# The last contraction tile of a quantised product in three bf16 parts, and split products in passes by piece

## The chip, the cores and the metric

The kernel runs on all 8 cores of one Trainium2 chip (trn2). Each core computes 128 of the 1024 token rows and no core waits for another. The metric is the device time in microseconds of the slowest core.

## The reference

What is computed, with `ln` a layer norm over the 1024 columns and `fq` the rounding to the integers 0 to 255 with a scale and a zero point:

```python
x = x + fq(ln(x), s1, z1) @ fq(ctx, s2, z2)          # ctx: 1024 x 1024, of this batch
n = ln(x); g = n @ gate.T                            # 8 experts, the best 2 by softmax
x = x + n @ W0.T + b0 + 2.0 * lora0(n, weights(g))   # rank 16 an expert
n = ln(x); e = softmax(n @ ctx.T)
x = x + e @ ctx
n = ln(x)
x = x + n @ W1.T + b1 + lora1(n)
```

## The kernel before

A core holds its 128 rows of `x` as one tile of 128 partitions by 1024 columns (`x_sb`). Every 1024 x 1024 matrix is read whole: `ctx` in 8 row tiles of 512 KB (the last in two halves), then `W0`, `ctx` transposed (`ctxt`) and `W1` in 8 pieces of 512 KB each. A piece `(h, i)` is output half `h` (512 columns) and contraction tiles `2i` and `2i + 1` of 8. All these reads stand in one queue, SyncE's, in the order x, ctx, W0 (with `a0` after its third piece), bb0, ctxt, coef, a1, W1, bb1, b1 (L213 to L234). W1's reads wait for `ffn0_done` 2, since W1 takes W0's place. Instructions of each engine run in the order in which they are written, and semaphores join the engines; the kernel has no scheduler.

**Quantised product (L740 to L800).** ScalarE scales a ctx tile (L604, the last in two halves at L614), VectorE rounds it (L308) and clips it (L311) to bf16 integers in `q2`, and TensorE runs it twice for each half: `column_sums` (L757, all ones on the left, into `aux`) and `rows_product` (L760, `q1_t` on the left, into `acc_a`). `q1_t` is the rounded `ln(x)` transposed (copied at L378). After the last tile ScalarE turns the column sums into zero-point terms (`rows`, L620), VectorE adds both to give x1 (L393, sum of the row beside it) and centres it (L402). Five matmuls that nothing reads follow on TensorE (`keep_busy(5)`, L765), then transposes of the column means of ctx (L809) and of the centred rows (L721).

**Split products.** A float32 product is computed as three fp32r products: both sides are cut in a high part (ScalarE, `w0_high`, `ctxt_high`, `ctx_high`, `w1_high`, and `split_high` for the rows from their transposes in `tp`) and a low part (VectorE, the `..._low` functions, the whole less the high part), and `product` (L727) runs (high, high), (high rows, low matrix), (low rows, high matrix) for one contraction tile after the other. So a piece's first matmul waits for its low part (`linear0`, `scores`, `linear1`). A few pieces aren't split but multiplied as plain float32 with the rows from `raw_rows`: W0's (1, 1) at L836, ctx tiles 1 and 2 at L911, and W1's (0, 0) at L943.

**W0 stage (L849 to L867).** TensorE's order: pieces (0,0), (0,1), (0,2), the gate and low-rank product (L856), (0,3), (1,0), the transpose of the gated low-rank rows `low_s` (L861), (1,1), `lora0(0)` (L847, which ends output half 0), (1,2), transposes of x2's half 0 (L721), (1,3), `lora0(1)`. VectorE finds the two experts between L413 and L430 while ScalarE gives the exponential (L640). x2 is added up by halves at L446, after the bias has been added at L437.

**Scores, values, W1.** `scores(h, k)` goes through ctxt; between them stand the transposes of x2's half 1, the transposes of the exponentials' half 0 after tile 4 of half 1, and the products that bring in the mean (L890, L902). Row maxima are VectorE's (L471), exponentials ScalarE's (L668). Then the value products (L911 and L921), x3 by halves at L523, its transposes, and `linear1` (L936), whose output is written in three parts, each with its own store.

## Time and profile before

| | us |
|---|---|
| median of 3 runs | 93.29 (92.79 to 94.73) |
| profiled execution, its own time | 92.93 |
| span in its trace, slowest core (core 3) | 91.1 |
| spans of the eight cores | 89.6 to 91.1 |
| TensorE busy, of the span | 78.9 |
| VectorE busy | 70.9 |
| ScalarE busy | 59.4 |
| GpSimd busy | 8.0 |

The profile is of one execution, and its rows are of core 3. The profiled execution's own time is 1.8 us more than its span; the rest lies before the first and after the last instruction.

### The profile page before, as it was taken

The numbers are of one execution on the slowest core, as the hardware profiler recorded it, in microseconds if no ns is written. First come the engines' busy times: TensorE is split into PE (matmuls) and PEld (weight loads), VectorE is DVE, ScalarE is ACT, GpSimd is POOL, SyncE is SP. The second block draws the span as 40 slices with busy tenths as digits, with TensorE's granted clock in tenths as the row PEclk, the third lists the DMA queues.
The fourth block names the chain that finished last, engine by engine and source line by source line (L and its number), as shares of the span: only waits on it lengthen the run. The fifth ranks groups of instructions, "written<-read, shape, count | busy, mean of one in ns | idle before, by whom it ended". The sixth has DMA issues, their size and how long they took to land.

```text
span 91.1 us, 1115 instructions; the slowest of 8 cores (89.6 to 91.1 us)
## 1 busy us (share of the span) xinstructions
PE 78.9 (87%) x365; PEld 52.3 (57%) x365; DVE 70.9 (78%) x130; ACT 59.4 (65%) x88; POOL 8.0 (9%) x35
## 2 busy tenths in 40 slices
PE   0159999886888999995999999999998999999970
PEld 0131524322355698453586786845885748898970
DVE  0652899679599965999998699899999556999720
ACT  3302995985989936885749786997407959992000
POOL 6604000003100030000000600000000000003000
PEclk9999999999999999999999999999999999999999
DMA  0899988999999999999999999999830000000041
GB/s 0 255 207 300 320 302 264 354 279 345 277 363 237 316 329 291 288 333 331 307 311 302 331 300 333 333 309 347 338 156 23 0 0 0 0 7 0 0 173 58
DMA packets 6201, 20.55 MB, mean 225 GB/s; under 512 B 819, under 2 KB 1075, under 8 KB 6196
## 3 DMA queue, kind: packets, MB, share of 16 engines
q1 hardware_dynamic: 6192, 20.48, 71.0%
q8 instruction: 3, 0.05, 0.2%
q14 instruction: 2, 0.02, 0.0%
q10 hardware_dynamic: 4, 0.00, 0.0%
HBM read 19.96 MB, written 0.52 MB: 225 GB/s over the span
## 4 chain that ended last, share of the span: by engine, by line
PE 30%; DMA 24%; DVE 21%; SPq 13%; issue 6%; ACT 3%; DVEq 0%; ACTq 0%
DMA w<-w_t 24%; PE acc_a L729 14%; SPq L219 6%; DVE ctx_lo L333 5%; PE acc_b L729 5%; SPq L215 4%; PE tp L721 3%; DVE w_lo L322 2%; PE acc_a L943 2%; PE aux L962 2%; DVE ctxt_lo L328 2%; SPq L217 2%; PE aux L729 2%; DVE t_lo L316 2%; DVE x_sb L515 1%
## 5 line engine op out<-in xcount | busy, mean ns | idle before, releaser
L604 ACT ACTIVATE y<-ctx_raw,small 128x1024 f32<-128x1024 f32 x7 | 8.7, 1238 | 7.1 <-DMA ctx_raw<-ctx 7.1
L328 DVE TENSOR_TENSOR ctxt_lo<-ctxt,ctxt_hi 128x1024 fp32r<-128x1024 f32 x8 | 9.6, 1218 | 0.8 <-ACT ctxt_hi L577 0.8
L577 ACT ACTIVATE ctxt_hi<-ctxt 128x1024 fp32r<-128x1024 f32 x8 | 8.2, 1051 | 1.6 <-DMA ctxt<-ctx_t 1.6
L322 DVE TENSOR_TENSOR w_lo<-w,w_hi 128x1024 fp32r<-128x1024 f32 x7 | 8.4, 1216 | 0.8 <-ACT w_hi L571 0.8
L571 ACT ACTIVATE w_hi<-w 128x1024 fp32r<-128x1024 f32 x7 | 7.3, 1054 | 2.3 <-DMA w<-w_t 2.3
L339 DVE TENSOR_TENSOR w_lo<-w,w_hi 128x1024 fp32r<-128x1024 f32 x7 | 8.3, 1219 | 0.6 <-ACT w_hi L592 0.6
L729 PE MATMUL acc_b<-w_hi,t_hi 128*128 128x512 f32 (+1 forms) x20 | 7.7, 385 | 0.5 <-DVE w_lo L322 0.4
L316 DVE TENSOR_TENSOR t_lo<-tp,t_hi 128x512 fp32r<-128x512 f32 x8 | 5.5, 687 | 2.9 <-ACT t_hi L557 2.9
L333 DVE TENSOR_TENSOR ctx_lo<-ctx_raw,ctx_hi 128x1024 fp32r<-128x1024 f32 x6 | 7.2, 1218 | 0.0
L592 ACT ACTIVATE w_hi<-w 128x1024 fp32r<-128x1024 f32 x7 | 7.2, 1051 | 0.0
L557 ACT ACTIVATE t_hi<-tp 128x512 fp32r<-128x512 f32 x8 | 4.7, 595 | 3.6 <-PE tp L721 3.6
L729 PE MATMUL acc_b<-w_hi,t_lo 128*128 128x512 f32 (+1 forms) x20 | 7.0, 349 | 0.0
L729 PE MATMUL acc_a<-ctxt_hi,t_hi 128*128 128x512 f32 x16 | 6.7, 420 | 0.3 <-DVE ctxt_lo L328 0.2
L729 PE MATMUL acc_b<-w_lo,t_hi 128*128 128x512 f32 (+1 forms) x20 | 6.9, 347 | 0.0
L308 DVE TENSOR_SCALAR q<-y 128x1024 bf16<-128x1024 f32 (+1 forms) x9 | 5.7, 628 | 1.4 <-ACT y L604 1.4
L729 PE MATMUL acc_a<-ctxt_hi,t_lo 128*128 128x512 f32 x16 | 6.3, 393 | 0.0
L729 PE MATMUL acc_a<-ctxt_lo,t_hi 128*128 128x512 f32 x16 | 6.3, 392 | 0.0
L757 PE MATMUL aux<-q,ones 128*128 128x512 bf16 x16 | 4.8, 382 | 1.6 <-DVE q L311 1.6
L748 PE MATMUL acc_b<-bias_row,ones_f 1*128 1x512 f32 x4 | 3.8, 1092 | 2.8 <-DMA bias_row<-b 2.8
L254 POOL TENSOR_SCALAR small<-small 128x1 f32<-128x1 f32 x3 | 1.2, 414 | 55.2 <-ACT rows L701 30.4
L585 ACT ACTIVATE ctx_hi<-ctx_raw 128x1024 fp32r<-128x1024 f32 x6 | 6.0, 1054 | 0.0
L729 PE MATMUL acc_a<-w_hi,t_hi 128*128 128x256 f32 (+1 forms) x14 | 4.8, 346 | 0.0
(196 smaller groups left out, 181.0 us busy)
## 6 DMA issues: line engine op xcount, KB each, us to landing
w<-w_t SPq DMA_DIRECT2D x16, 512.0 KB, 17.4
ctxt<-ctx_t SPq DMA_DIRECT2D x8, 512.0 KB, 21.1
ctx_raw<-ctx SPq DMA_DIRECT2D x7, 512.0 KB, 10.6
bb<-bb_t SPq DMA_DIRECT2D x2, 512.0 KB, 19.9
a<-a_t SPq DMA_DIRECT2D x1, 544.0 KB, 18.8
x_sb<-x SPq DMA_DIRECT2D x1, 512.0 KB, 4.9
ctx_raw<-ctx SPq DMA_DIRECT2D x2, 256.0 KB, 13.9
a<-a_t SPq DMA_DIRECT2D x1, 512.0 KB, 18.9
```

What stands on the lines that cost most here:

```text
L308: return nc.vector.tensor_scalar(dst, v, MAGIC, MAGIC, ALU.add, ALU.subtract)
L316: nc.vector.tensor_tensor(out=lo, in0=bank(g).rearrange("p (k r) -> p k r", k=KH), in1=hi.bitcast(F32), op=ALU.subtract).then_inc(lo_done, 1)
L322: nc.vector.tensor_tensor(out=w0_lo[:, h, pk(i), :], in0=w0[:, h, pk(i), :], in1=w0_hi[:, h, pk(i), :].bitcast(F32), op=ALU.subtract).then ...
L328: nc.vector.tensor_tensor(out=ctxt_lo[:, h, pk(i), :], in0=ctxt[:, h, pk(i), :], in1=ctxt_hi[:, h, pk(i), :].bitcast(F32), op=ALU.subtract ...
L333: nc.vector.tensor_tensor(out=ctx_lo[:, k, :], in0=ctx_raw[:, k, :], in1=ctx_hi[:, k, :].bitcast(F32), op=ALU.subtract).then_inc(ctx_lo_do ...
L339: nc.vector.tensor_tensor(out=w1_lo[:, h, pk(i), :], in0=w1[:, h, pk(i), :], in1=w1_hi[:, h, pk(i), :].bitcast(F32), op=ALU.subtract).then ...
L571: nc.scalar.activation(w0_hi[:, h, pk(i), :], w0[:, h, pk(i), :], ACT.Copy).then_inc(w0_hi_done, 1)
L577: nc.scalar.activation(ctxt_hi[:, h, pk(i), :], ctxt[:, h, pk(i), :], ACT.Copy).then_inc(ctxt_hi_done, 1)
L585: nc.scalar.activation(ctx_hi[:, k, :], ctx_raw[:, k, :], ACT.Copy).then_inc(ctx_hi_done, 1)
L592: nc.scalar.activation(w1_hi[:, h, pk(i), :], w1[:, h, pk(i), :], ACT.Copy).then_inc(w1_hi_done, 1)
L604: nc.scalar.activation(y2[:, k % RING, :], ctx_raw[:, k, :], ACT.Identity, bias=z2_mid, scale=inv_s2, accum_out=y2_sum[:, k:k + 1]).then_i ...
L729: last = nc.tensor.matmul(dst, left[l][:, k, :], right(r, k), start=start and i == 0, stop=stop and i == 2)
```

## The change

1. **Last contraction tile.** GpSimd takes tile 7 of `q1_t` less `z1_mid` in float32 and cuts the result into three bf16 parts (five instructions on 128 x 128, queued ahead of its work on the context means). TensorE runs the three parts against the last tile of `q2` in each half in place of one `rows_product`, and tile 7's columns are no longer summed; `colsum_done` comes with tile 6. `rows_product(6, 1)` stands between the halves.
2. **W0 stage.** From W0's fourth piece on a piece runs in three passes of two contraction tiles (high and high, low rows, low matrix), each with its own wait (`one_pass`). The transpose of `low_s` stands after the first matmul of W0's (1, 1). Both `lora0` matmuls stand before (1, 2). VectorE adds the bias (before at L437) ahead of `w0_low((1, 0))`, and adds up x2's half 0 ahead of `ctx_low(5)`. ScalarE copies `mean_rows` before `w0_high((1, 2))`, and runs `w0_high((1, 3))` before the copy of `low_t`.
3. **Scores.** Passes by piece here too. On VectorE `ctxt_low` (0,1), (0,2), (0,3) stand one place later against the splits of x2. On ScalarE `ctxt_high((0, 1))` comes after x2's first split. The exponentials' first transposes stand after two pieces of half 1 (four tiles) instead of five tiles.
4. **W1 stage.** W1's (0, 0) is split as well, so `w1_high` and `w1_low` run 8 times instead of 7; `linear1` goes by passes (high and high, low matrix, low rows). x3's first transposes stand one contraction tile later. On ScalarE three `w1_high` precede the shift of x3, and the rows' high part precedes their raw copy.

```diff
+            pool.wait_ge(q1_t_ready, 1)
+            own(nc.gpsimd.tensor_scalar(q1_last[:, :], q1_t[:, KT - 1, :], z1_mid, None, ALU.subtract))
+            own(nc.gpsimd.tensor_copy(q1_parts[:, 0, :], q1_last[:, :]))
+            own(nc.gpsimd.tensor_tensor(out=q1_last[:, :], in0=q1_last[:, :], in1=q1_parts[:, 0, :], op=ALU.subtract))
+            own(nc.gpsimd.tensor_copy(q1_parts[:, 1, :], q1_last[:, :]))
+            nc.gpsimd.tensor_tensor(out=q1_parts[:, 2, :], in0=q1_last[:, :], in1=q1_parts[:, 1, :],
+                                    op=ALU.subtract).then_inc(q1_parts_ready, 1)
...
+            pe.wait_ge(q1_parts_ready, 1)
             for h in range(2):
+                if h == 1:
+                    rows_product(KT - 2, 1)
                 pe.wait_ge(q2_ready, KT + h)
-                column_sums(KT - 1, h).then_inc(colsum_done, 1)
-                rows_product(KT - 1, h).then_inc(qmm_done, 1)
+                for i in range(3):
+                    last = nc.tensor.matmul(acc_a[:, h, :], q1_parts[:, i, :], q2[:, KT - 1, cs(h)], start=False, stop=(i == 2))
+                last.then_inc(qmm_done, 1)
...
+            def one_pass(dst, left, right, i, l, r, start=False, stop=False):
+
+                for k in range(i * PK, (i + 1) * PK):
+                    last = nc.tensor.matmul(dst, left[l][:, k, :], right(r, k), start=start and k == i * PK,
+                                            stop=stop and k == (i + 1) * PK - 1)
+                return last
...
-            def scores(h, k):
-                if k % PK == 0:
-                    pe.wait_ge(ctxt_lo_done, ALL.index((h, k // PK)) + 1)
...
+            def scores(h, i):
+                x2_half = ROW_NO["x2", 0 if i < PIECES // 2 else 1]
+                if (h, i) == (0, 0):
                     pe.wait_ge(mean_rows_ready, 2)
-                product(acc_a[:, h, :], split_rows["x2"], ctxt_half(h), k, k == 0, False)
+                pe.wait_ge(hi_done, x2_half + 1)
+                pe.wait_ge(ctxt_hi_done, ALL.index((h, i)) + 1)
+                one_pass(acc_a[:, h, :], split_rows["x2"], ctxt_half(h), i, 0, 0, start=(i == 0))
+                pe.wait_ge(lo_done, x2_half + 1)
+                one_pass(acc_a[:, h, :], split_rows["x2"], ctxt_half(h), i, 1, 0)
+                pe.wait_ge(ctxt_lo_done, ALL.index((h, i)) + 1)
+                one_pass(acc_a[:, h, :], split_rows["x2"], ctxt_half(h), i, 0, 1)
...
-                        if (j, h, k) == (1, 1, 1):
+                        if (j, h, k) == (1, 1, 2):
                             transposes(("x3", 0))
```

TensorE at the end of the quantised product, first before, then changed (`q_54` is `q2`, `ones_82` the ones, `aux` the column sums; `x2` is both halves or two of one group):

```order
L757 MATMUL aux<-q_54,ones_82 128x512 x2
L760 MATMUL acc_a<-q_54,q_t 128x512 x2
L757 MATMUL aux<-q_54,ones_82 128x512
L760 MATMUL acc_a<-q_54,q_t 128x512
L757 MATMUL aux<-q_54,ones_82 128x512
L760 MATMUL acc_a<-q_54,q_t 128x512
L765 MATMUL tp<-q_54,ones_82 128x512 x5
```

```order
L769 MATMUL aux<-q_54,ones_82 128x512 x2
L772 MATMUL acc_a<-q_54,q_t 128x512
L818 MATMUL acc_a<-q_54,q_parts 128x512 x3
L772 MATMUL acc_a<-q_54,q_t 128x512
L818 MATMUL acc_a<-q_54,q_parts 128x512 x3
L777 MATMUL tp<-q_54,ones_82 128x512 x5
```

Two column sums and two products have become six products, and one product of tile 6 has moved between the halves.

TensorE in the W0 stage, from `low_s`'s transpose to the transposes of x2's half 0, before and changed (`w_59` is `w0` unsplit, `bb_76` is `bb0`, `t_hi_69` and `t_lo_70` the rows' parts):

```order
L861 MATMUL aux<-ident,low_s 128x128
L836 MATMUL acc_b<-w_59,x_t 128x512 x2
L847 MATMUL acc_b<-bb_76,low_t 128x512
L729 MATMUL acc_b<-w_hi,t_hi_69 128x512
L729 MATMUL acc_b<-w_lo,t_hi_69 128x512
L729 MATMUL acc_b<-w_hi,t_lo_70 128x512
L729 MATMUL acc_b<-w_hi,t_hi_69 128x512
L729 MATMUL acc_b<-w_lo,t_hi_69 128x512
L729 MATMUL acc_b<-w_hi,t_lo_70 128x512
L721 MATMUL tp<-ident,x_sb 128x128 x4
```

```order
L847 MATMUL acc_b<-w_59,x_t 128x512
L851 MATMUL aux<-ident,low_s 128x128
L847 MATMUL acc_b<-w_59,x_t 128x512
L868 MATMUL acc_b<-bb_76,low_t 128x512
L869 MATMUL acc_b<-bb_76,low_t 128x512
L838 MATMUL acc_b<-w_hi,t_hi_69 128x512 x2
L838 MATMUL acc_b<-w_hi,t_lo_70 128x512 x2
L838 MATMUL acc_b<-w_lo,t_hi_69 128x512 x2
L733 MATMUL tp<-ident,x_sb 128x128 x4
```

The transpose of `low_s` has moved behind one plain float32 matmul, and the second `lora0` matmul has come ahead of (1, 2) from behind (1, 3).

VectorE from W0's last low parts to the split of x2's half 1, before and changed (`t_lo_72`, `t_hi_71` are x2's parts, `w_59` again `w0`):

```order
L322 TENSOR_TENSOR w_lo<-w_59,w_hi 128x1024
L437 TENSOR_TENSOR x_sb<-x_sb,bias 128x1024
L322 TENSOR_TENSOR w_lo<-w_59,w_hi 128x1024
L333 TENSOR_TENSOR ctx_lo<-ctx_raw,ctx_hi 128x1024
L446 SCALAR_TENSOR_TENSOR x_sb,small<-acc_b,small,x_sb 128x512
L328 TENSOR_TENSOR ctxt_lo<-ctxt,ctxt_hi 128x1024 x2
L316 TENSOR_TENSOR t_lo_72<-tp,t_hi_71 128x512
L446 SCALAR_TENSOR_TENSOR x_sb,small<-acc_b,small,x_sb 128x512
L457 TENSOR_SCALAR small<-small 128x1
L458 TENSOR_SCALAR small<-small 128x2
L328 TENSOR_TENSOR ctxt_lo<-ctxt,ctxt_hi 128x1024
L316 TENSOR_TENSOR t_lo_72<-tp,t_hi_71 128x512
```

```order
L333 TENSOR_TENSOR w_lo<-w_59,w_hi 128x1024 x2
L456 SCALAR_TENSOR_TENSOR x_sb,small<-acc_b,small,x_sb 128x512
L344 TENSOR_TENSOR ctx_lo<-ctx_raw,ctx_hi 128x1024
L339 TENSOR_TENSOR ctxt_lo<-ctxt,ctxt_hi 128x1024
L327 TENSOR_TENSOR t_lo_72<-tp,t_hi_71 128x512
L456 SCALAR_TENSOR_TENSOR x_sb,small<-acc_b,small,x_sb 128x512
L467 TENSOR_SCALAR small<-small 128x1
L468 TENSOR_SCALAR small<-small 128x2
L339 TENSOR_TENSOR ctxt_lo<-ctxt,ctxt_hi 128x1024
L327 TENSOR_TENSOR t_lo_72<-tp,t_hi_71 128x512
```

The bias addition has left this stretch (it stands before the low part of (1, 0)), the first half of x2 comes two instructions of 1024 columns earlier, and only two low parts of ctxt stand before the split of x2's half 1 where three stood.

## Rows read from the trace of the kernel before

**Rows 1.** Busy by stretch: length, PE, PEld, DVE, ACT, POOL, PEclk, DMA share, GB/s.

```profile
15.40:20.28 4.88, 4.19 (x26) 1.71 (x26) 3.39 (x7) 3.98 (x7) 0.00 (x0) 1.00 1.04 321
20.28:22.80 2.52, 1.78 (x9) 0.50 (x6) 2.41 (x6) 1.56 (x4) 0.77 (x2) 1.00 0.97 332
46.00:60.00 14.00, 13.72 (x62) 10.24 (x61) 12.37 (x19) 11.32 (x18) 1.41 (x2) 1.00 0.98 315
```

**Rows 2.** Timeline from 21 to 27 us: start, us, engine, line, instruction, [idle before].

```profile
21.49 0.60 PE L757 MATMUL aux<-q,ones 128*128 128x512 bf16 x2 [0.74 <-DVE q L311]
...
22.84 1.45 ACT L620 ACTIVATE rows<-aux,small 128x512 f32<-128x512 f32 x2 [1.00 <-PE aux L757]
...
23.08 0.38 PE L760 MATMUL acc_a<-q,q_t 128*128 128x512 bf16 x1
...
23.29 1.24 PE L765 MATMUL tp<-q,ones 128*128 128x512 bf16 x5
23.73 0.75 DVE L393 SCALAR_TENSOR_TENSOR x_sb<-acc_a,small,rows 128x512 f32<-128x512 f32 x1 [0.93 <-ACT rows L620]
...
25.98 1.09 PE L721 MATMUL tp<-ident,rows 128*128 128x128 f32 x8
```

**Rows 3.** Timeline: three instructions of GpSimd (POOL), and one of VectorE.

```profile
1.67 0.29 POOL L263 CAST ident<-ident 128x128 bf16<-128x128 f32 x1
...
31.91 0.19 POOL L254 TENSOR_SCALAR small<-small 128x1 f32<-128x1 f32 x1 [7.07 <-ACT rows L635]
...
50.02 1.22 DVE L328 TENSOR_TENSOR ctxt_lo<-ctxt,ctxt_hi 128x1024 fp32r<-128x1024 f32 x1
...
50.43 0.86 POOL L254 TENSOR_SCALAR small<-small 128x1 f32<-128x1 f32 x1 [17.66 <-ACT rows L658]
```

**Rows 4.** Timeline from 36 to 46 us, the end of the W0 stage.

```profile
36.91 0.39 PE L729 MATMUL acc_b<-w_hi,t_lo 128*128 128x512 f32 x1
...
37.35 0.33 PE L861 MATMUL aux<-ident,low_s 128*128 128x128 f32 x1
37.52 1.89 PE L836 MATMUL acc_b<-w,x_t 128*128 128x512 f32 x4
...
42.65 0.63 PE L721 MATMUL tp<-ident,x_sb 128*128 128x128 f32 x4 [1.00 <-DVE x_sb L446]
43.04 0.48 PE L729 MATMUL acc_b<-w_hi,t_hi 128*128 128x512 f32 x1
...
44.49 1.02 PE L847 MATMUL acc_b<-bb,low_t 128*128 128x512 f32 x2
45.48 0.47 PE L729 MATMUL acc_a<-ctxt_hi,t_hi 128*128 128x512 f32 x1
```

**Rows 5.** Timeline from 45 to 50 us, scores of half 0.

```profile
45.33 1.06 ACT L577 ACTIVATE ctxt_hi<-ctxt 128x1024 fp32r<-128x1024 f32 x1 [0.47 <-DMA ctxt<-ctx_t]
...
47.58 0.60 ACT L557 ACTIVATE t_hi<-tp 128x512 fp32r<-128x512 f32 x1 [1.19 <-PE tp L721]
...
48.21 0.69 DVE L316 TENSOR_TENSOR t_lo<-tp,t_hi 128x512 fp32r<-128x512 f32 x1 [0.39 <-ACT t_hi L557]
...
49.05 0.47 PE L729 MATMUL acc_a<-ctxt_hi,t_hi 128*128 128x512 f32 x1
```

**Rows 6.** Timeline from 53 to 56 us, exponentials of half 0.

```profile
53.21 0.68 DVE L471 TENSOR_REDUCE small<-acc_a 128x1 f32<-128x512 f32 x1
...
54.85 0.19 ACT L668 ACTIVATION_READ_ACCUMULATOR e_sb<-acc_a,small 128x1 f32 x1
...
55.33 0.50 PE L729 MATMUL acc_a<-ctxt_hi,t_hi 128*128 128x512 f32 x1 [0.17 <-DVE ctxt_lo L328]
```

**Rows 7.** Timeline from 70 to 75 us, TensorE at the start of W1.

```profile
70.76 0.63 PE L721 MATMUL tp<-ident,x_sb 128*128 128x128 f32 x4 [0.46 <-DVE x_sb L523]
...
72.73 1.95 PE L943 MATMUL acc_a<-w,x_t 128*128 128x512 f32 x4
74.64 0.63 PE L721 MATMUL tp<-ident,x_sb 128*128 128x128 f32 x4
```

More of the change, by code:

```diff
@@ L112, in two_layer_kernel @@
         low, low_at = place("low", [P, LOW], F32)
-        low_s, _ = place("low_s", [P, ER], F32)
+        low_s, low_s_at = place("low_s", [P, ER], F32)
+        q1_last, _ = place("q1_last", [P, P], F32, over=low_s_at)
+        q1_parts, _ = place("q1_parts", [P, 3, P], BF16)
         low_t, low_t_at = place("low_t", [P, P], F32)
@@ L408, in _ @@
             w0_low((0, 3))
+            dve.wait_ge(bias_copied, 1)
+            nc.vector.tensor_tensor(out=x_sb[:, :], in0=x_sb[:, :], in1=bias[:, :], op=ALU.add).then_inc(x1_biased, 1)
             w0_low((1, 0))
@@ L435, in _ @@
             w0_low((1, 2))
-            dve.wait_ge(bias_copied, 1)
-            nc.vector.tensor_tensor(out=x_sb[:, :], in0=x_sb[:, :], in1=bias[:, :], op=ALU.add).then_inc(x1_biased, 1)
             w0_low((1, 3))
-            ctx_low(5)
             def x2_half(h):
@@ L636, in _ @@
             w0_high((1, 0))
+            act.wait_ge(rows_zeroed, 1)
+            for h in range(2):
+                act.wait_ge(mean_tr_done, h + 1)
+                nc.scalar.activation(mean_rows[0:3, cs(h)], acc_a[0:3, h, :], ACT.Copy).then_inc(mean_rows_ready, 1)
             w0_high((1, 2))
@@ new lines, in lora0 @@
+            def lora0():
+                pe.wait_ge(low_t_ready, 1)
+                pe.wait_ge(bb0_in, 16)
+                nc.tensor.matmul(acc_b[:, 0, :], low_t[:, :], bb0[:, cs(0)], start=False, stop=True).then_inc(ffn0_done, 1)
+                nc.tensor.matmul(acc_b[:, 1, :], low_t[:, :], bb0[:, cs(1)], start=False, stop=False)
+            pe.wait_ge(hi_done, ROW_NO["x1", 0] + 1)
+            pe.wait_ge(w0_hi_done, 1)
+            one_pass(acc_b[:, 0, :], split_rows["x1"], w0_half(0), 0, 0, 0, start=True)
@@ L843, in lora0 @@
[L843 to L851 removed]
+                    product(acc_b[:, 0, :], split_rows["x1"], w0_half(0), k, False, False)
             pe.wait_ge(a0_in, 16)
@@ L859, in _ @@
             linear0(1, 0)
[L860 to L861 removed]
             linear0(1, 1)
[L863 removed]
+            lora0()
             linear0(1, 2)
@@ L895, in _ @@
                 if h == 1:
-                    for k in range(KT):
-                        scores(1, k)
-                        if k == 4:
+                    for i in range(PIECES):
+                        scores(1, i)
+                        if i == 1:
                             transposes(("e", 0))
@@ L938, in linear1 @@
                 for i in pieces:
-                    if (part, i) == (0, 0):
-                        pe.wait_ge(x3_raw_done, 1)
-                        pe.wait_ge(w1_in[0, 0], 16)
-                        for k in range(PK):
-                            last = nc.tensor.matmul(acc, x_t[:, k, :], w1[:, 0, k, :], start=(k == 0), stop=False)
-                        continue
-                    pe.wait_ge(w1_lo_done, W1_SPLIT.index((columns.start // HALF, i)) + 1)
-                    for k in range(i * PK, (i + 1) * PK):
-                        last = product(acc, split_rows["x3"], w1_part(columns), k, k == 0, part == 2 and k == KT - 1)
+                    piece = W1_ORDER.index((columns.start // HALF, i))
+                    x3_half = ROW_NO["x3", 0 if i < PIECES // 2 else 1]
+                    pe.wait_ge(hi_done, x3_half + 1)
+                    pe.wait_ge(w1_hi_done, piece + 1)
+                    one_pass(acc, split_rows["x3"], w1_part(columns), i, 0, 0, start=(i == 0))
+                    pe.wait_ge(w1_lo_done, piece + 1)
+                    one_pass(acc, split_rows["x3"], w1_part(columns), i, 0, 1)
+                    pe.wait_ge(lo_done, x3_half + 1)
+                    last = one_pass(acc, split_rows["x3"], w1_part(columns), i, 1, 0, stop=(part == 2 and i == PIECES - 1))
                 return last
```

120 lines of the change are left out of this document (52 added, 68 removed).

## The prediction, made before the changed kernel ran

> **What bounds the kernel now.** I read the busy time by stretch first, then TensorE's timeline for its gaps and who ended each, then the timelines of VectorE and ScalarE around them. From 46 to 60 us TensorE is busy 13.72 of 14.00 us and VectorE 12.37, at granted clock 1.00 (the level of 2.4 GHz), while the DMA is busy 0.98 of the time [rows 1]. So TensorE's program order sets the end here, and what can be won is its gaps and its instructions. The DMA still sets when some pieces arrive: ScalarE waits 0.47 us for a piece of ctxt, which it takes at 45.33 [rows 5]. Elsewhere TensorE waits for short chains through the other engines: 1.00 us before x2's transposes, released by x2's addition on VectorE [rows 4], 0.46 before x3's [rows 7]. A matmul of 512 columns is shown 0.39 long but the next starts 0.23 behind it, so a gap from issue to issue is 0.16 longer than the idle time shown: 1.16 and 0.62. I follow one quantity, how much earlier TensorE stands at the same instruction than in the trace of before.
>
> **The unit.** Six split matmuls of 512 columns go from 43.04 to 44.49, 1.45 us: 0.23 each and 0.08 more for the first behind another kind. Four transposes take 0.39 (42.65 to 43.04) and a plain float32 matmul 0.86 (44.49, with 0.13 of waiting, to 45.48) [rows 4]. A pass holds two of the same six matmuls, so the new order costs nothing; only the waits differ.
>
> **Part 1, the last tile.** Tile 6's sums begin at 21.49. A matmul here takes 0.38 and its reader starts 0.1 behind it, so ScalarE's terms start at 21.97 in place of 22.84, and the first is ready 0.89 later (22.84 to 23.73), at 22.86 [rows 2]. But TensorE now has seven products of 0.22 behind tile 6's first, where it had four matmuls. From 22.15, when the last tile's first half is rounded, three products of half 0 end and are readable at 23.06, half 1's at 23.93. VectorE adds half 0 at 23.06 and half 1 at 23.93; before it began at 23.73 and took 0.68 to half 1, 24.41 [rows 2]. The centred rows come 0.48 earlier. TensorE doesn't get all of it: its five idle-filling matmuls start at 23.67 in place of 23.29 and end at 24.75, the eight mean transposes take one more, so x's transposes start at 25.75 in place of 25.98 [rows 2]. I take 0.25.
>
> GpSimd's five instructions start at 15.4 with `q1_t`. One on 128 x 128 took 0.29 [rows 3]; with two operands and the wait on itself I take 0.4 to 0.7, so 2 to 3.5 us, over by 19 and ahead of 22.15. They are covered by tiles 4 to 6, in which VectorE idles 1.49 of 4.88 us up to 20.28 [rows 1]. The danger is in the same rows: a GpSimd operation on one column took 0.19 at 31.91 but 0.86 at 50.43, ending at 51.29, just behind VectorE's subtraction of two SBUF operands that ran from 50.02 to 51.24 [rows 3]. GpSimd sat out a VectorE instruction there. The GPSIMD Engine Reference of the Trainium skill (section Specifications) says that GpSimd's SBUF interface is shared with VectorE, with contention where VectorE reads two SBUF inputs or runs in a two-port mode; the trace agrees for the first kind, 0.86 against 0.19. That rule would put the parts off behind rounding and clipping too, and is the mechanism of the first rival.
>
> **Part 2, the W0 stage.** `low_s` waits for the expert chain, which waits for ScalarE's high part of (1, 2), and that for the DMA, so it doesn't come earlier. TensorE could have gone on at 37.14 (36.91 and 0.23) and transposed it at 37.35 [rows 4]; now the first plain matmul of (1, 1) covers the wait: 0.21. Then `lora0` for half 0 ends near 39.7. VectorE has the bias addition behind it and is through both low parts at 39.5, two of 1.13 behind 37.3, so x2's half 0 is added from 39.8 to 40.6, while TensorE still has `lora0` for half 1 and (1, 2) before it. The gap of 1.16 before x2's transposes goes. The second `lora0` is moved, not removed. The wait of 0.13 before the first score goes too, and the plain matmuls that now end before a split one add 0.08. 0.25 + 0.21 + 1.16 + 0.13 - 0.08 = 1.67: the scores start at 43.81 in place of 45.48 [rows 4]. The bias addition, 1.2 us, fills a gap in which VectorE waited for the high part of (1, 0); without that cover it would put off the expert chain by at most its length.
>
> **Part 3, the scores.** Here some is lost. ScalarE now takes (0, 3) of ctxt, which it had at 45.33, before it splits x2's half 1; 0.95 later, at 46.28, it starts on the split, 0.60 long, and VectorE's 0.69 ends at 47.6 [rows 5]. Only behind that comes `ctxt_low((0, 2))`, which stood ahead of the split: with a small instruction 0.07 + 1.22 [rows 3], ready at 48.85. TensorE's third pass of (0, 2) is due at 43.81 + 1.45 + 0.39 + 1.45 + 0.95, 48.05, and waits to 48.9. It loses 0.85 and wins back 0.28 that it waited before 49.05 (45.48 + 1.45 + 0.39 + 1.45 = 48.77) [rows 4, 5]: 1.67 + 0.28 - 0.85 = 1.10. Before, half 1's second piece ended 0.33 ahead of 55.33 (0.17 shown), at 55.00; now at 53.90. The exponentials of half 0 are wanted there. The chain from the row maximum to its last record took 1.83 (53.21 to 55.04) [rows 6], and VectorE can start it at 52.2, three low parts of 1.13 behind 48.82, so they are ready at 54.05. That costs 0.15 where 0.33 was waited: 1.10 + 0.33 - 0.15 = 1.28. The exponential also stands behind the high part of ctxt's last piece. At 315 GB/s [rows 1] a piece of 512 KB lands each 1.66 us, the last at 52.0, early enough; at 2 us each it lands at 53.3, and the wait is 0.65. I take 0.15. The value products follow as before, their feeders moving up with them.
>
> **Part 4, W1.** x3's transposes stand one tile (0.68) later, while the half they need, ready about 0.1 before 70.76, moves up to 69.4. TensorE is there at 69.54 (70.76 - 0.62 - 1.28 + 0.68), so the 0.62 goes [rows 7]. W1's first piece took 1.91 (72.73 to 74.64, plain matmuls) behind 0.13 of waiting (70.76 + 0.39 + 1.45 = 72.60); it is now 1.45, behind 0.14 for the rows' high part [rows 7]. 1.28 + 0.62 + 0.13 + 1.91 - 1.45 - 0.14 = 2.35. The eighth pair of high and low parts costs ScalarE 1.06 and VectorE 1.22: ScalarE's falls into its long wait for x3, VectorE's before x3's half 0, behind which I see no later reader. From there TensorE has no gap before or now, and the tail is the same.
>
> **The sum.** 92.93 less 2.35 is 90.6 us, against the profiled execution's own time. The median shown, 93.29, is 0.36 above that. A measurement tells about 2% from no change.
>
> **The rivals.** First, GpSimd comes late. From 20.28 to 22.80 VectorE idles only 0.11 us, and 1.49 before [rows 1]. With two or three gaps in 1.49 us, four of five instructions of 0.4 fit; if the fifth sits out the rest, it ends at 23.1. TensorE then starts its seven products at 23.2, half 1 is readable at 25.0, and all from there is 1.1 later than in the sum: 91.7. For it: 0.86 against 0.19 [rows 3]. Against it: rounding has one SBUF operand, and no row shows GpSimd sitting that out. Chance 0.17.
>
> Second, the covers are thinner than I have them: ctxt's last piece late costs 0.5; `low_t`, now copied behind the high part of (1, 3), costs 0.4 if that piece comes 1 us behind the pace above; x3's half 0, 0.14 ahead, costs 0.4 if VectorE slips by half an instruction. Two of the three give 91.5. For it: ScalarE's waits for the DMA [rows 5]; against: each needs its own delay. Chance 0.2.
>
> Third, slower than before. GpSimd's parts are so slow that TensorE's wait exceeds the whole gain: `q1_parts` later than 22.15 + 2.35 = 24.5, from 1.8 us for each of the five. At 2.2 each they are ready at 26.4, and the kernel takes 94.8. For it: nothing of this width and two operands has a row, and everything of TensorE stands behind the wait; against: 0.29 for a cast of that size, 0.86 for one held up [rows 3]. Chance 0.04.
>
> Fourth, the sum is too small: the low part of (0, 2) doesn't hold TensorE, since ctxt lands earlier, and all 0.48 of the start comes through, 0.85 and 0.23 more: 89.5. Chance 0.07.
>
> **How the numbers follow.** The sum has 0.52. The range of 8 in 10 goes from 89.8, between the sum and the fourth, to 91.8, just beyond the first rival. Faster by over 2% means under 91.1: nearly all of the sum, the fourth, and a small part of the second, 0.60. Within 2%: the first rival, most of the second, what is left of the sum, 0.36. Slower by over 2%: the third, 0.04.
>
> **What would show it.** Right, if in the changed profile x2's transposes have no idle time before them and stand near 42.0, the first score matmul near 43.8, one wait of 0.6 to 1.0 us stands in (0, 2) of the scores with ctxt's low part as its releaser, x3's transposes come without idle time near 69.5, and GpSimd's last part ends before 22. Wrong, if TensorE waits for GpSimd at 22, if the scores start later than 44.5, or if a new gap of over 0.5 us stands behind 50 us.

## The result, and the profile after

The changed kernel takes 90.75 us, the median of 5 runs (90.05 to 90.91), against 93.34 us (92.79 to 94.73) beside it: a ratio of 0.971, 95% interval 0.965 to 0.977. A second set of runs, beside the kernel before again, gave 90.53 against 93.04, ratio 0.972 (0.968 to 0.976). Executions more than 1.5% above the fastest of their kernel are left out of the ratios, but not of the times, which are medians of all. The forecast was 90.6. Its profiled execution took 90.87 us at a span of 89.0, against 92.93 and 91.1.

Spans and granted clock by core, three of eight lines:

```profile
core 1: 87.2 us, clock 1.000
...
core 3: 87.9 us, clock 0.997
...
core 7: 89.0 us, clock 1.000
```

The slowest core is now core 7, where it was core 3, so a row of one can't be set against a row of the other by its clock time. What can be compared is the distance from one instruction to the next on the same core, and that turned out almost rigid: from the start of VectorE's last clip of `q2` (called T0 below, 22.47 on core 3 before, 22.37 on core 7 after) to the start of TensorE's last matmuls, the eight cores of the kernel before took 65.28 to 65.65 us. The changed kernel's took 62.37 to 62.43 on four cores and 63.08 to 63.50 on four. The table is worked out from the timelines, each entry the difference of two start times: T0, then to x's transposes, to `low_s`'s transpose, to x2's first transposes, to the first score, to x2's second transposes, to the transpose of the row sums, to the exponentials' first transposes, to the value products, to the exponentials' second transposes, to x3's first, to x3's second, to the product with `a1`, to the last group of matmuls; and the whole.

```
              T0    x tp  low_s  x2tp0  score  x2tp1   sums   etp0  values   etp1  x3tp0  x3tp1     a1    end   all
before c4   22.31   3.53  11.12   5.18   2.83   1.47   3.56   5.62    2.98   3.49   8.17   3.88   4.72   8.76  65.31
before c3   22.47   3.51  11.37   5.30   2.83   1.46   3.57   5.62    2.98   3.49   8.16   3.88   4.72   8.76  65.65
after  c0   22.08   3.23  11.88   4.08   1.82   1.37   3.92   4.68    3.68   3.43   8.19   2.80   4.66   8.64  62.38
after  c3   21.34   3.21  12.84   4.13   1.82   1.37   3.92   4.68    3.68   3.43   8.20   2.79   4.66   8.64  63.37
after  c7   22.37   3.24  11.86   4.09   1.82   1.37   5.03   4.69    3.68   3.43   8.20   2.80   4.65   8.64  63.50
```

(The last entry of after is 0.12 short, since the trace shows its last two matmuls as one group.) A core without trouble, as core 0, gains 65.31 - 62.38 - 0.12 = 2.8 us. Core 7 loses 1.11 of it between x2's second transposes and the row sums, core 3 loses 0.96 before `low_s`. Both places stand behind a transfer: on core 7 ScalarE waits 1.00 us for a piece of ctxt (rows below), on core 3 it waits 1.31 us for W0's (1, 2). A core's clock time is T0 plus this distance, and T0 itself spreads from 21.15 to 22.55 over the eight cores; core 7 is the slowest since it is late in both.

The timeline of the changed kernel, core 7, the end of the quantised product, which answers to [rows 2]:

```profile
22.15 0.81 PE L818 MATMUL acc_a<-q,q_parts 128*128 128x512 bf16 x3
...
22.99 0.75 DVE L404 SCALAR_TENSOR_TENSOR x_sb<-acc_a,small,rows 128x512 f32<-128x512 f32 x1 [0.30 <-PE acc_a L818]
...
23.01 0.81 PE L818 MATMUL acc_a<-q,q_parts 128*128 128x512 bf16 x3
...
23.66 1.24 PE L777 MATMUL tp<-q,ones 128*128 128x512 bf16 x5
...
25.61 1.04 PE L733 MATMUL tp<-ident,rows 128*128 128x128 f32 x8
```

TensorE runs the parts with no wait; VectorE now waits for products, not for ScalarE's terms. x's transposes stand 3.24 behind T0 in place of 3.51: 0.27.

GpSimd on the same core, with VectorE's second rounding (L319) and clip (L322) of the stretch put in by time, which answers to [rows 3]:

```profile
16.35 1.14 POOL L285 TENSOR_SCALAR q_last<-q_t,small 128x128 f32<-128x128 bf16 x1 [6.32 <-DVE q_t L389]
17.27 0.77 DVE L319 TENSOR_SCALAR q<-y 128x1024 bf16<-128x1024 f32 x1
17.56 0.62 POOL L286 CAST q_parts<-q_last 128x128 bf16<-128x128 f32 x1
18.07 0.43 DVE L322 TENSOR_SCALAR q<-q 128x1024 bf16<-128x1024 bf16 x1
18.27 0.52 POOL L287 TENSOR_TENSOR q_last<-q_last,q_parts 128x128 f32<-128x128 f32 x1
...
19.56 0.52 POOL L289 TENSOR_TENSOR q_parts<-q_last,q_parts 128x128 bf16<-128x128 f32 x1
```

The last part is there at 20.08, 2.07 ahead of TensorE's first use at 22.15. A cast takes 0.62 beside VectorE's rounding where one took 0.29 alone [rows 3]. The ends tell why: the cast is over 0.14 behind the end of the rounding in which it began (18.18 and 18.04), the subtraction 0.29 behind the end of the clip (18.79 and 18.50).

The W0 stage, scores and W1 on core 7, which answer to [rows 4], [rows 6] and [rows 7]:

```profile
37.47 0.27 PE L851 MATMUL aux<-ident,low_s 128*128 128x128 f32 x1
...
41.56 0.60 PE L733 MATMUL tp<-ident,x_sb 128*128 128x128 f32 x4
...
43.38 0.62 PE L838 MATMUL acc_a<-ctxt_hi,t_hi 128*128 128x512 f32 x2
...
54.47 0.63 PE L733 MATMUL tp<-ident,e_sb 128*128 128x128 f32 x4
...
69.78 0.60 PE L733 MATMUL tp<-ident,x_sb 128*128 128x128 f32 x4
...
71.11 0.70 PE L838 MATMUL acc_a<-w_hi,t_hi 128*128 128x512 f32 x2
...
72.58 0.60 PE L733 MATMUL tp<-ident,x_sb 128*128 128x128 f32 x4
```

No row of these has an idle time before it. x2's and x3's transposes are no longer waited for, and W1's first piece takes 1.47 (71.11 to 72.58) where it took 1.91.

Scores of half 0 on core 7, which answer to [rows 5]:

```profile
45.69 1.06 ACT L589 ACTIVATE ctxt_hi<-ctxt 128x1024 fp32r<-128x1024 f32 x1 [1.00 <-DMA ctxt<-ctx_t]
46.65 0.58 ACT L569 ACTIVATE t_hi<-tp 128x512 fp32r<-128x512 f32 x1
...
47.26 0.69 DVE L327 TENSOR_TENSOR t_lo<-tp,t_hi 128x512 fp32r<-128x512 f32 x1 [1.41 <-ACT t_hi L569]
...
47.28 0.73 PE L838 MATMUL acc_a<-ctxt_hi,t_hi 128*128 128x512 f32 x2 [0.54 <-ACT t_hi L569]
...
49.21 0.73 PE L838 MATMUL acc_a<-ctxt_lo,t_hi 128*128 128x512 f32 x2 [0.47 <-DVE ctxt_lo L339]
```

Here is the chain that the forecast described, but with more in it: ScalarE waits 1.00 us for the piece (0, 3), the split of x2's half 1 stands behind it, VectorE idles 1.41 us for the split, and TensorE waits twice in the third piece, (0, 2): 0.54 before the first pass and 0.47 before the third. The chain of waits that ended last says the same; its longest piece is the transfer, behind it stand these instructions of ScalarE and VectorE, and from there on it is TensorE:

```profile
23.73 21.93 DMA ctxt<-ctx_t
...
46.75 0.49 ACT t_hi L569
...
47.26 0.69 DVE t_lo L327
...
48.02 1.14 DVE ctxt_lo L339
```

On core 3 the same piece was there when ScalarE came to it:

```profile
35.11 1.06 ACT L583 ACTIVATE w_hi<-w 128x1024 fp32r<-128x1024 f32 x1 [1.31 <-DMA w<-w_t]
...
42.65 2.94 ACT L589 ACTIVATE ctxt_hi<-ctxt 128x1024 fp32r<-128x1024 f32 x3
45.49 0.59 ACT L569 ACTIVATE t_hi<-tp 128x512 fp32r<-128x512 f32 x1
...
48.06 0.73 PE L838 MATMUL acc_a<-ctxt_lo,t_hi 128*128 128x512 f32 x2 [0.42 <-DVE ctxt_lo L339]
```

In the scores (the first row is W0's) ScalarE runs three high parts one behind the other and then the split, none with a wait, and TensorE waits once. The piece didn't come earlier there: by its issue and the time to its landing it was there about 23.2 us behind T0 on core 3 as on core 7, but core 3 had already lost its 0.96 at `low_s` and no longer met it. On core 0 it was there at 21.7. So two kinds of cores stand side by side in one execution, and the time is that of the slowest.

### The profile page after: what moved, and what is told of

Its sections match the earlier page's. It is cut to its first block, busy times and chain, and to the rows that moved or that the text cites. A ratio compares the mean times of both kernels' runs of the same rounds, so it can differ in the third digit from the quotient of the medians.

```text
span 89.0 us, 1147 instructions; the slowest of 8 cores (87.2 to 89.0 us)
## 1 busy us (share of the span) xinstructions
PE 79.2 (89%) x369; PEld 53.7 (60%) x369; DVE 72.5 (81%) x131; ACT 60.3 (68%) x89; POOL 13.1 (15%) x40
## 4 chain that ended last, share of the span: by engine, by line
PE 42%; SPq 25%; DMA 25%; DVE 3%; ACT 2%; issue 1%
DMA ctxt<-ctx_t 25%; PE acc_a L838 18%; SPq L221 10%; PE aux L741 6%; SPq L226 5%; SPq L217 5%; PE acc_b L942 4%; PE acc_b L838 3%; PE acc_b L741 3%; PE tp L733 2%; SPq L224 2%; PE aux L991 2%; SPq L219 1%; DVE ctxt_lo L339 1%; ACT ctxt_hi L589 1%
## 5 line engine op out<-in xcount | busy, mean ns | idle before, releaser
L350 DVE TENSOR_TENSOR w_lo<-w,w_hi 128x1024 fp32r<-128x1024 f32 x8 | 9.5, 1216 | 0.0
L333 DVE TENSOR_TENSOR w_lo<-w,w_hi 128x1024 fp32r<-128x1024 f32 x7 | 8.4, 1218 | 0.0
L583 ACT ACTIVATE w_hi<-w 128x1024 fp32r<-128x1024 f32 x7 | 7.3, 1058 | 1.5 <-DMA w<-w_t 1.4
L604 ACT ACTIVATE w_hi<-w 128x1024 fp32r<-128x1024 f32 x8 | 8.1, 1052 | 0.0
L319 DVE TENSOR_SCALAR q<-y 128x1024 bf16<-128x1024 f32 (+1 forms) x9 | 5.8, 644 | 0.9 <-ACT y L616 0.8
L838 PE MATMUL acc_a<-ctxt_hi,t_hi 128*128 128x512 f32 x16 | 5.2, 409 | 0.5 <-ACT t_hi L569 0.5
L838 PE MATMUL acc_b<-w_hi,t_hi 128*128 128x512 f32 (+1 forms) x18 | 5.4, 382 | 0.3 <-ACT t_hi L569 0.3
L838 PE MATMUL acc_a<-ctxt_lo,t_hi 128*128 128x512 f32 x16 | 5.1, 399 | 0.5 <-DVE ctxt_lo L339 0.5
L838 PE MATMUL acc_a<-ctxt_hi,t_lo 128*128 128x512 f32 x16 | 5.1, 398 | 0.0
L838 PE MATMUL acc_b<-w_lo,t_hi 128*128 128x512 f32 (+1 forms) x18 | 4.7, 343 | 0.0
L838 PE MATMUL acc_b<-w_hi,t_lo 128*128 128x512 f32 (+1 forms) x18 | 4.7, 343 | 0.0
L259 POOL TENSOR_TENSOR small<-small 128x1 f32<-128x1 f32 x4 | 4.0, 988 | 5.1 <-DVE small L375 4.8
```

The lines of the kernel that those rows point to most:

```text
L333: nc.vector.tensor_tensor(out=w0_lo[:, h, pk(i), :], in0=w0[:, h, pk(i), :], in1=w0_hi[:, h, pk(i), :].bitcast(F32), op=ALU.subtract).then ...
L350: nc.vector.tensor_tensor(out=w1_lo[:, h, pk(i), :], in0=w1[:, h, pk(i), :], in1=w1_hi[:, h, pk(i), :].bitcast(F32), op=ALU.subtract).then ...
L583: nc.scalar.activation(w0_hi[:, h, pk(i), :], w0[:, h, pk(i), :], ACT.Copy).then_inc(w0_hi_done, 1)
L604: nc.scalar.activation(w1_hi[:, h, pk(i), :], w1[:, h, pk(i), :], ACT.Copy).then_inc(w1_hi_done, 1)
L838: last = nc.tensor.matmul(dst, left[l][:, k, :], right(r, k), start=start and k == i * PK, stop=stop and k == (i + 1) * PK - 1)
```

## The experiments

Each was timed in five rounds beside the kernel before. Single comparisons of times are good to 0.4 to 0.6%; the stretches of the table above, taken on cores where no transfer is waited for, repeat within 0.05 us, so the traces decide what the times can't.

**Part 1 alone**, the kernel before with the parts and without the last column sums (the diff of the last tile as shown ahead of the prediction):

> The kernel before with part 1 alone (GpSimd's three bf16 parts, no column sums of the last tile). My theory: x's transposes come about 0.25 us earlier, but TensorE then waits that much longer for the transpose of low_s, whose time the DMA sets through W0's (1, 2), so the time stays at 93.3, ratio 1.00. Rival, the sum of the prediction taken term by term: 0.25 us less, 93.1, ratio 0.997.

Measured: 93.62 us against 93.56, ratio 0.997 (0.993 to 1.002). All eight cores have x's transposes 3.23 to 3.24 behind T0 in place of 3.52, 0.28 earlier. On four cores 0.4 reaches the end (64.9 in place of 65.3). On the other four the stretch to `low_s`'s transpose is 11.7 to 12.6 in place of 11.1 to 11.4. TensorE on core 2:

```profile
36.71 0.33 PE L881 MATMUL aux<-ident,low_s 128*128 128x128 f32 x1 [1.41 <-DVE low_s L442]
```

and ScalarE, which holds the expert chain, on the same core:

```profile
34.42 1.06 ACT L583 ACTIVATE w_hi<-w 128x1024 fp32r<-128x1024 f32 x1 [2.28 <-DMA w<-w_t]
```

The gain is real and is given back where W0's (1, 2) lands late. The theory holds on late cores and falls on the others; the time can't tell.

**Without part 1**, the changed kernel with the last tile as before:

> The changed kernel without part 1 (the last tile as before). My theory: what part 1 wins is lost again at the scores' third piece, where TensorE waits for a chain that the landing of ctxt's (0, 3) sets (the split of x2's half 1 and the low part of (0, 2) behind it), so the time stays within 0.1 us of the changed kernel's 90.75. Rival, the sum of the prediction: 0.25 us more, 91.0.

Measured: 90.85, ratio 0.973 (0.968 to 0.978), within 0.1 of the changed kernel's. Six cores have 62.75 to 62.80 in place of 62.38, 0.28 of it before x's transposes and 0.1 before `low_s`; of the other two, one was held by late pieces and one by its clock (in the last section). By the time alone the theory holds; by the traces the rival does on a core that is not held. That a late landing takes part 1's gain back was seen at W0's (1, 2), with part 1 alone; at ctxt's (0, 3), as the theory has it, no run shows it.

**VectorE's low part of (0, 2) first**

```diff
             ctxt_low((0, 1))
+            ctxt_low((0, 2))
             split_low(("x2", 1))
...
-            ctxt_low((0, 2))
             ctxt_low((0, 3))
```

> The changed kernel with VectorE's low part of ctxt (0, 2) ahead of the split of x2's half 1, as it stood before; nothing else. It fills VectorE's idle 1.41 us at 45.9. My theory: the wait for that low part (0.47 shown at 49.2) goes, VectorE stands 1.1 us earlier from there on, and the kernel gains 0.5 to 0.8: 90.0 to 90.2. Rival: VectorE isn't late there, the wait moves to the next piece, and the time stays at 90.75.

Measured: 90.39, ratio 0.968 (0.963 to 0.974), between theory and rival and not distinguishable from the changed kernel. The stretch to the row sums is 3.91 to 4.02 on every core, where the changed kernel has up to 5.03. But on cores that aren't held it stays 3.92, so the order of VectorE's two instructions is worth nothing there: the split is then what the second pass waits for. And on four cores the exponentials' transposes come 4.99 to 5.10 after the row sums in place of 4.68. Core 3, ScalarE and TensorE:

```profile
51.92 1.06 ACT L589 ACTIVATE ctxt_hi<-ctxt 128x1024 fp32r<-128x1024 f32 x1 [0.59 <-DMA ctxt<-ctx_t]
```

```profile
53.89 0.63 PE L733 MATMUL tp<-ident,e_sb 128*128 128x128 f32 x4 [0.39 <-ACT e_sb L680]
```

The wait has moved to the next transfer, ctxt's (1, 3), behind whose high part the exponential stands. My theory of a plain gain fell.

**W1's first piece plain again**

```diff
+                    if (part, i) == (0, 0):
+                        pe.wait_ge(x3_raw_done, 1)
+                        pe.wait_ge(w1_in[0, 0], 16)
+                        for k in range(PK):
+                            last = nc.tensor.matmul(acc, x_t[:, k, :], w1[:, 0, k, :], start=(k == 0), stop=False)
+                        continue
```

> The changed kernel with W1's (0, 0) multiplied as plain float32 again, with x3's raw copy ahead of its high part on ScalarE as before. Theory of the prediction: 1.91 us of plain matmuls in place of 1.45, 0.3 to 0.5 us more: 91.1 to 91.2. Rival: TensorE must wait for VectorE's x3 anyway, the split doesn't matter: 90.75.

Measured: 91.07, ratio 0.977 (0.971 to 0.982). From x3's first to its second transposes it is 3.25 on all eight cores in place of 2.80: 0.45, the difference of plain and split matmuls, as forecast.

**ScalarE's split ahead of the late piece**

```diff
+            split_high(("x2", 1))
             ctxt_high((0, 3))
-            split_high(("x2", 1))
```

> The changed kernel with ScalarE's split of x2's half 1 ahead of the high part of ctxt's (0, 3) instead of behind it. My theory: on cores where that piece lands late, the landing holds the split, the split holds VectorE and that TensorE, which takes the stretch from the first score to the transpose of the row sums from 5.29 us to 5.7 to 6.4 in the changed kernel. Without it that stretch is at most 5.3 on every core, and the time falls by 0.3 to 0.8 to about 90.3. Rival: VectorE's three instructions in a row hold that stretch whatever ScalarE does, and late cores stay late: no change, 90.75.

Measured: 90.64, ratio 0.968 (0.964 to 0.972), no more distinguishable from the changed kernel than the third. The stretch from the first score to the row sums is 5.58 to 5.61 on all eight cores. So the landing did hold the late cores: without it behind the split, none is over 5.61, where the changed kernel had 5.29 on five cores and 5.68, 6.21 and 6.40 on three. (Most of the 5.68 had come ahead of that piece: 1.69 to x2's second transposes in place of 1.37.) The piece was late here too, if less: on three cores it landed 22.6 to 22.9 us behind T0, and in the changed kernel's second execution a landing at 22.6 had cost 0.44. Landings at 23.1 and 23.2, which had cost 0.92 and 1.11 in the first, didn't come in this one. But it isn't the 5.3 that I expected. VectorE on core 0 shows what took the 0.3:

```profile
45.99 0.16 DVE L473 TENSOR_TENSOR sum_cols<-small,sum_cols 128x1 fp32r<-128x1 f32 x1 [0.34 <-ACT sum_cols L668]
```

ScalarE's small copy of the sums stayed behind the piece, and VectorE waits for it ahead of its low part of (0, 2). One core of this execution, core 5, took 64.3 all the same: it lost 1.6 at the quantised product, by its clock (in the last section). A core that isn't held takes 62.70 here in place of 62.38: the edit protects late cores and costs the others 0.3.

**The scores tile by tile again**

```diff
-                one_pass(acc_a[:, h, :], split_rows["x2"], ctxt_half(h), i, 0, 0, start=(i == 0))
                 pe.wait_ge(lo_done, x2_half + 1)
-                one_pass(acc_a[:, h, :], split_rows["x2"], ctxt_half(h), i, 1, 0)
                 pe.wait_ge(ctxt_lo_done, ALL.index((h, i)) + 1)
-                one_pass(acc_a[:, h, :], split_rows["x2"], ctxt_half(h), i, 0, 1)
+                for k in range(i * PK, (i + 1) * PK):
+                    product(acc_a[:, h, :], split_rows["x2"], ctxt_half(h), k, k == 0, False)
```

> The changed kernel with the scores' pieces in the order of before (tile by tile, the first matmul behind the low parts of rows and ctxt), all else as changed. My theory: the passes are worth what four matmuls can run ahead of a low part that holds the piece: at (0, 2) 0.93 us, so 0.8 to 1.0 more: 91.6. Rival, the prediction's unit sentence read strictly (the new order costs and brings nothing): 90.75.

Measured: 91.72, ratio 0.983 (0.979 to 0.987), 1 us more than the changed kernel. The stretch to the row sums is 4.77 in place of 3.92 (0.85), and the first score comes 2.21 behind x2's transposes in place of 1.82 (0.39), since it now stands behind the low part of x2 as well. (On core 1 that is ready at 43.15, the matmul was due at 43.02 and starts at 43.40; what the last 0.25 are, the rows don't say.) Both hold on all eight cores, but for 0.15 more on two. The passes are worth 1.3 us on a core that isn't held, more than any other edit taken back here. They are worth it in the new order, though: in the kernel before, tile by tile, the stretch from the first score to the value products took 13.63, and with passes it takes 13.65. They don't shorten the stretch; they let TensorE come to it 1.65 us earlier and not give most of that back in waits for VectorE's low parts (0.91 shown before the third piece on core 1 here).

**VectorE's order ahead of x2 undone**

```diff
-            dve.wait_ge(bias_copied, 1)
-            nc.vector.tensor_tensor(out=x_sb[:, :], in0=x_sb[:, :], in1=bias[:, :], op=ALU.add).then_inc(x1_biased, 1)
             w0_low((1, 0))
...
             w0_low((1, 2))
+            dve.wait_ge(bias_copied, 1)
+            nc.vector.tensor_tensor(out=x_sb[:, :], in0=x_sb[:, :], in1=bias[:, :], op=ALU.add).then_inc(x1_biased, 1)
...
-            x2_half(0)
             ctx_low(5)
+            x2_half(0)
```

> The changed kernel with VectorE's bias addition and its low part of ctx tile 5 back where they stood ahead of x2's half 0. By the durations x2's half 0 is then ready 1.8 us later, against 1.2 us that TensorE has in hand before x2's transposes: TensorE waits 0.5 to 0.7 there. Theory of the prediction: that goes through to the end, 91.3 to 91.4. Rival: on cores where ctxt's landing holds the scores it is absorbed, and the slowest core's time stays within 0.2 of 90.75.

Measured: 91.21, ratio 0.978 (0.975 to 0.982). From `low_s` to x2's transposes it is 4.32 to 5.30 in place of 4.08, over 0.4 in the middle, and the rest of the chain is unchanged: it goes through on all cores. The stretch to the row sums stayed 3.90 to 3.93 on every core here; so the rival, that a late landing would absorb it, fell or wasn't met: a TensorE that comes later no longer meets the late piece.

**GpSimd slowed**

```diff
-            own(nc.gpsimd.tensor_copy(q1_parts[:, 0, :], q1_last[:, :]))
+            for _ in range(8):
+                own(nc.gpsimd.tensor_copy(q1_parts[:, 0, :], q1_last[:, :]))
```

> The changed kernel with GpSimd's first cast made eight times instead of once (same result). Seven more at 0.62 + 0.09 us put the last part 5.0 us later, at about 25.1 in place of 20.1, where TensorE wants it at 22.15. Theory of the prediction (third rival's mechanism): from where it decides, each us goes through, 2.9 us more: 93.6, so it isn't faster than the kernel before any longer. Rival: waits at the scores and at the exponentials take up to 0.8 of it: 92.8 to 93.0.

Measured: 92.10, ratio 0.980 (0.973 to 0.986). By the ratio it is 91.5, under the forecast and under the rival. The eight casts took less than I had taken, 0.53 each, so GpSimd's five steps take 6.92 us on core 7 where they took 3.73: 3.2 more, not 5.0. Core 7:

```profile
17.91 4.28 POOL L287 CAST q_parts<-q_last 128x128 bf16<-128x128 f32 x8
...
23.19 0.43 POOL L290 TENSOR_TENSOR q_parts<-q_last,q_parts 128x128 bf16<-128x128 f32 x1
```

```profile
23.67 0.82 PE L819 MATMUL acc_a<-q,q_parts 128*128 128x512 bf16 x3 [1.54 <-POOL q_parts L290]
```

x's transposes stand 4.65 behind T0 on five cores in place of 3.24, and those cores take 63.8 in place of 62.4: 1.41 at the start, 1.40 at the end. Core 3, whose T0 was latest (22.93), waits for nothing and takes 62.38. Past the point from which it decides each us goes through, as forecast, and up to there it is free. That the five have the same 4.65, with T0 from 21.24 to 22.50, comes from VectorE: on each of them the first subtraction ends 0.28 behind the end of VectorE's last rounding, however early it began (0.47 or 0.71 long), and GpSimd's last part is ready 1.11 to 1.12 behind T0. The size that I expected was off by the number that I had put on a cast, and by what the later instructions gained from it: the second cast took 0.29 where it had taken 0.63.

**The changed kernel again, and three beside it**

> The changed kernel unaltered, for a comparison on the same chip with the three beside it. Expected: 90.6 to 90.9, ratio 0.97, and on some cores, not on all, more than 5.3 us from the first score to the transpose of the row sums.

Measured: 90.53, ratio 0.972 (0.968 to 0.976). From the first score to the row sums: 5.28 to 5.30 on five cores, 5.52, 5.73 and 6.06 on cores 6, 2 and 3, where the first time it was cores 5, 6 and 7.

x3's transposes one tile earlier:

```diff
-                        if (j, h, k) == (1, 1, 2):
+                        if (j, h, k) == (1, 1, 1):
```

> The changed kernel with x3's first transposes one contraction tile earlier, where they stood before. Theory of the prediction: TensorE then waits for x3's half 0 again, but W1's first piece needs the rows' high part, and with the transposes earlier that comes earlier too, so of the 0.62 us only 0.1 to 0.4 is lost: 90.9 to 91.1. Rival: the move is worth all of the 0.62: 91.4.

Measured: 90.88, ratio 0.977 (0.974 to 0.981). x3's first transposes come 8.02 behind the exponentials' in place of 8.20, its second 3.23 behind those in place of 2.80: 0.25 lost, not 0.62. With the transposes earlier, less is hidden behind them but the rows' high part is also earlier.

Low part first, and the exponentials' transposes after three pieces (the edit of the third experiment, and this one):

```diff
-                        if i == 1:
+                        if i == 2:
                             transposes(("e", 0))
```

> The changed kernel with VectorE's low part of ctxt (0, 2) ahead of the split of x2's half 1 and the exponentials' first transposes after three pieces of half 1 instead of two. My theory: both waits that a late landing of ctxt causes are then covered, (0, 3) at the scores and (1, 3) at the exponentials, so all cores take the same time and the slowest gains: 90.0 to 90.3. Rival: the transposes now come so late that the value products wait for their raw copy, 90.7 or more.

Measured: 91.48, ratio 0.976 (0.971 to 0.981). The theory fell: the time is on the rival's side, by another path. The late pieces of ctxt cost nothing any longer (the sums 3.91 to 3.93, the transposes 5.82 to 5.86 on all cores), but VectorE waits 0.55 us for the split of the exponentials, its row maximum of half 1 comes later, and so do the second exponentials. TensorE on core 0:

```profile
60.92 0.63 PE L733 MATMUL tp<-ident,e_sb 128*128 128x128 f32 x4 [0.58 <-ACT e_sb L680]
```

From the value products to the second transposes it is 4.18 in place of 3.43 on every core. The whole is 62.95 on a core without trouble, 0.6 more than in the changed kernel. (The span of this execution, 90.1, is that of core 7, which lost another 1.6 by its clock, and the time of 91.48 isn't all the edit's: by the ratio it is 90.8.)

Low part first, and the exponential ahead of the high part of (1, 3):

```diff
-            ctxt_high((1, 3))
...
             exponentials(0)
+            ctxt_high((1, 3))
```

> The changed kernel with VectorE's low part of ctxt (0, 2) ahead of the split and ScalarE's first exponential ahead of the high part of ctxt's (1, 3). My theory: the exponential no longer waits for the DMA, but the high part of (1, 3) comes 1 us later and VectorE waits for it, by 0.5 to 1.0 us, which goes through to the end: 90.8 to 91.4. Rival: VectorE has time there, and the late cores gain: 90.2.

Measured: 91.16, ratio 0.979 (0.976 to 0.983). The stretch to the second exponentials' transposes is 4.12 to 4.16 in place of 3.43, 0.7 lost, as in the one before. VectorE waits 0.75 us on core 0 for the high part of (1, 3), as forecast, and is otherwise full in this stretch, so the wait goes through. None of these beats the changed kernel beyond what the measurement tells.

## Why the prediction was right, and where it wasn't

**Part 1** was put at 0.25; it measured 0.28 on all cores. That VectorE would be held by products, and TensorE by its idle-filling matmuls, came out as worked out. GpSimd was over at 20.1, not by 19: its instructions took 0.52 to 1.14 where I had taken 0.4 to 0.7 with their waits. I had held against the first rival that no row shows GpSimd sitting out a rounding, which has one SBUF operand. It does: 0.62 for a cast beside a rounding, 0.29 alone, with ends that follow VectorE's. The GPSIMD Engine Reference of the Trainium skill (section Specifications) states that GpSimd shares its SBUF interface with VectorE, with contention where VectorE has two SBUF inputs or runs in a two-port mode; these traces agree that access is shared, and no run here shows in which mode a rounding runs. But none of the five was kept out for more than two of VectorE's instructions, so they were over 2.07 us before TensorE's use: the rival's mechanism was there and its condition wasn't met. The slowed GpSimd confirmed its price, 1.4 us lost at the end for 1.4 us waited.

**Part 2**: the scores were to start 1.67 earlier against T0; on cores 4 before and 0 after it is 22.66 to 21.01, 1.65. On core 3, where W0's (1, 2) lands late, `low_s` takes 0.96 of it back; the forecast had that chain hanging on the transfer, but with no term for a later one. The gap before x2's transposes went, and undoing VectorE's order brought a part of it back.

**Part 3** is the step that failed in its description, though not in the sum. I had one wait of 0.85 before the third pass, taken from one landing time on one core. On cores where ctxt's (0, 3) is in time the wait is 0.58 from issue to issue (0.42 shown), and the exponentials cost nothing, so from the first score to the value products a core takes 13.65 where it took 13.63: 0.02 lost, not 0.39. On core 7, where it lands latest, there are two waits, 0.54 and 0.47 shown, and 1.14 is lost. The sign that I had named, one wait of 0.6 to 1.0 us in (0, 2), shows as idle time on no core. The forecast's value lies between two kinds of cores, neither of which it described. That the landing is the cause was shown by taking it from in front of the split: all cores then took 5.6 us to the row sums, for landings up to 22.9 behind T0; for the later ones it is what the rows of core 7 say.

**Part 4** was put at 1.07 for the stretch over x3's transposes and W1's first piece; it measured 8.17 + 3.88 - 8.19 - 2.80 = 1.06. Its shares were attributed too neatly: plain against split matmuls 0.45 alone, as forecast, but the place of the transposes 0.25 and not 0.62, since one of the two hides the other.

**The unit** was wrong in one sentence: the new order of six matmuls costs nothing, but it brings much. Without the scores' passes 1.3 us are lost on a core that isn't held (1 us of time). The forecast had them inside its arithmetic, since it put the third pass behind the low part and the first two ahead of it, and didn't give them as a term.

**The sum** was 2.35. A core that isn't held gained 2.8, and the slowest, held by a transfer, 2.1 by the profiled executions (92.93 to 90.87); the medians say 2.6 (93.34 to 90.75). The two misses, too large a loss in part 3 on one kind of core and too small a one on the other, lie on both sides of it, and the start, 92.93, lay 0.4 under the median of before: that the forecast is within 0.2 of the median is in part luck. Of the rivals, the second had the right kind of cause, covers made thinner by late transfers, which hold three or more cores of each of the changed kernel's two executions. None of its three places was the costly one: that was ctxt's (0, 3), with W0's (1, 2) behind it.

## What to carry to other kernels

When one engine is followed through its gaps, take the distances from a mark in the program and take them on every core: what is rigid shows to a few hundredths of a us, and what varies names the transfer that varies. A split product in passes lets the part that needs no low half run ahead, which here was worth more than moving single instructions: it is what kept the earlier start from being lost again in waits for low parts. Look at what stands in the queue behind an instruction that waits for a transfer: the split of x2 needed nothing from the piece ahead of it and cost late cores up to 1.1 us.
